# Delta rule: the triangular solve folded into state and output tables

### What does this kernel compute?

```python
def step(S, inp):
    qt, kt, vt, at, bt = inp
    v_hat = jnp.einsum('bij,bi->bj', S, kt)
    err = vt - v_hat
    S = at[:, None, None] * S + bt[:, None, None] * (kt[:, :, None] * err[:, None, :])
    o = jnp.einsum('bij,bi->bj', S, qt)
    return (S, o)
_, O = lax.scan(step, S0, (Q, K, V, alpha, beta))
```

### Which lines change?

The inverse is no longer formed. A table `folded` of 24 rows (16 of K_OUT, 8 of MIX) by 8 columns is multiplied from the right by the inverse through back substitution, column 7 first: each column is the sum of the columns from it on, times weights of -beta and the decayed products of keys. The scan then applies K_OUT and MIX to the error itself, in four steps. GpSimd makes all 15 row products and K_OUT, VectorE puts the row sums of the next unit between the folds, ScalarE copies the folded tables into the record (449 numbers a chunk, 513 before). In the scan GpSimd writes its products once, and TensorE adds all 24 of them.

```diff
-SOLVE, MIX = 0, CHUNK * CHUNK
-K_IN = MIX + CHUNK * CHUNK
-K_OUT = K_IN + CHUNK * HD
-Q_IN = K_OUT + CHUNK * HD
+K_OUT = 0
+MIX = K_OUT + CHUNK * HD
+FOLDED = MIX + CHUNK * CHUNK
+K_IN = FOLDED
+Q_IN = K_IN + CHUNK * HD
...
 # delta_chunks, SyncE: stores of a unit
                         sp.wait_ge(in_ready, number * 2 + 2)
-                        sp.wait_ge(solve_copied, number * 2 + 2)
-                        sp.wait_ge(k_out_ready, number + 1)
-                        sp.wait_ge(mix_ready, number + 1)
+                        sp.wait_ge(decay_copied, number + 1)
+                        sp.wait_ge(fold_copied, number + 1)
...
 # delta_chunks, GpSimd
+                def k_out(unit):
                     pool.wait_ge(g_step, (unit + 1) * C)
+                    if unit >= 1:
+                        pool.wait_ge(fold_copied, unit * RUNS)
+                    nc.gpsimd.tensor_tensor(folded[:, :, 0:HD].rearrange("p m i s -> p m s i"), by_chunk(kq[:, unit % 2, 0]),
+                                            g[:, unit % 2, :, C, 1:].unsqueeze(3).broadcast_to([P, N, C, HD]), ALU.mult).then_inc(k_out_ready, 1)
...
+                for unit in range(UNITS):
+                    multiply_rows(unit)
+                    k_out(unit)
+                    inputs(unit)
...
 # delta_chunks, ScalarE: of each unit
                     if unit + 1 < UNITS:
                         turn(unit + 1)
-                        bank(unit + 1)
...
+                    act.wait_ge(weights_ready, unit + 1)
+                    nc.scalar.activation(weights[:].rearrange("p n s t -> p n (s t)")[:, :, 0:C * C:C + 1], beta, ACT.Copy).then_inc(diagonal_ready, 1)
...
+                    act.wait_ge(fold_step, (unit + 1) * FOLDS)
+                    for run in range(RUNS):
+                        at = slice(run * CHUNKS, (run + 1) * CHUNKS)
+                        nc.scalar.activation(record[:, run, :, 0:FOLDED], folded[:, at].rearrange("p m r s -> p m (r s)"), ACT.Copy).then_inc(fold_copied, 1)
...
 # delta_chunks, VectorE
+                def fold(unit, s):
...
+                    out = folded if last else fold_terms
+                    nc.vector.tensor_tensor(out[:, :, :, s:], folded[:, :, :, s:],
+                                            weights[:, :, s, s:].unsqueeze(2).broadcast_to([P, N, ROWS, C - s]), ALU.mult).then_inc(fold_step, 1)
+
+                def fold_sum(unit, s):
+
+                    dve.wait_ge(fold_step, unit * FOLDS + 2 * (C - 1 - s))
+                    nc.vector.tensor_reduce(folded[:, :, :, s], fold_terms[:, :, :, s:], AX.X, ALU.add).then_inc(fold_step, 1)
...
                 for unit in range(UNITS):
-                    row_sums(unit)
-                    k_out(unit)
-                    invert(unit)
-                    mixes(unit)
-                    if unit + 1 < UNITS:
+                    more = unit + 1 < UNITS
+                    tables(unit)
+                    if more:
                         decays(unit + 1)
+                    for s in range(C - 1, -1, -1):
+                        fold(unit, s)
+                        if more:
+                            row_sum(unit + 1, 2 * (C - 1 - s))
+                        if s < C - 1:
+                            fold_sum(unit, s)
+                        if more and s >= 1:
+                            row_sum(unit + 1, 2 * (C - 1 - s) + 1)
...
 # delta_recurrence
-        STEP = 6
+        STEP = 4
...
-                        for e in range(FOLD):
-                            mm = nc.tensor.matmul(sums[:, 0:COLUMNS], c["identity"][:], o_halves[:, slot, e].rearrange("p m q -> p (m q)"),
-                                                  start=e == 0, stop=e == FOLD - 1)
+                        for e in range(HD + C):
+                            mm = nc.tensor.matmul(sums[:, 0:COLUMNS], c["identity"][:], o_terms[:, slot, e].rearrange("p m j t -> p (m j t)"),
+                                                  start=e == 0, stop=e == HD + C - 1)
...
-                            each = o_terms[:, m % 2].rearrange("p j t e -> p (j t) e")
-                            nc.gpsimd.tensor_tensor(o_halves[:, slot, :, m].rearrange("p e q -> p q e"), each[:, :, 0:FOLD], each[:, :, FOLD:],
-                                                    ALU.add).then_inc(o_halves_ready, 1)
...
                         elif at == 2:
-                            ins = product(u_terms[:, m % 2, js], table[:, SOLVE:SOLVE + C * C], error[:, m % 2, js], C, C)
-                        elif at == 3:
-                            ins = nc.vector.tensor_reduce(u[:, m % 2, js], u_terms[:, m % 2, js], AX.X, ALU.add)
-                        elif at == 4:
-                            ins = product(s_terms[:, m % 2, js, :, 0:C], table[:, K_OUT:K_OUT + C * HD], u[:, m % 2, js], HD, C)
+                            ins = product(s_terms[:, m % 2, js, :, 0:C], table[:, K_OUT:K_OUT + C * HD], error[:, m % 2, js], HD, C)
```

More of the change, by code:

```diff
@@ L1544, in delta_chunks @@
     C = CHUNK
+    ROWS = HD + C
     with Scope(nc, stage) as s:
@@ L1549, in delta_chunks @@
         g = s.sb("g", [P, 2, N, C + 1, C + 1])
-        solve = s.sb("solve", [P, 2, N, C, C])
         terms = s.sb("terms", [P, 3, N, C, HD])
-        own_terms = s.sb("own_terms", [P, 2, N, C, HD])
-        solve_terms = s.sb("solve_terms", [P, N, C - 1, C - 1])
+        folded = s.sb("folded", [P, N, ROWS, C])
+        fold_terms = s.sb("fold_terms", [P, N, ROWS, C])
         record = s.sb("record", [P, RUNS, CHUNKS, RECORD])
         gram = s.ps("gram", [P, 2, N, C, C])
-        k_bank = s.ps("k_bank", [P, UNIT, HD])
+        weights = s.ps("weights", [P, N, C, C])
         k_loaded, q_loaded, ab_loaded = s.sem("k_loaded"), s.sem("q_loaded"), s.sem("ab_loaded")
[L1558 to L1561, removed]
+        turned, zeroed, g_step, negated = s.sem("turned"), s.sem("zeroed"), s.sem("g_step"), s.sem("negated")
+        terms_ready, terms_read = s.sem("terms_ready"), s.sem("terms_read")
+        low_ready, weights_ready, diagonal_ready = s.sem("low_ready"), s.sem("weights_ready"), s.sem("diagonal_ready")
+        k_out_ready, mix_ready, fold_step = s.sem("k_out_ready"), s.sem("mix_ready"), s.sem("fold_step")
+        fold_copied, decay_copied, in_ready = s.sem("fold_copied"), s.sem("decay_copied"), s.sem("in_ready")
         stored = [s.sem(f"stored{run}") for run in range(RUNS)]
@@ L1564, in delta_chunks @@
         rows = [(w, t) for t in range(C) for w in range(2) if w == 1 or t >= 1]
-        own_rows = [(0, 3), (1, 3), (0, 5), (1, 7)]
-        pool_rows = [row for row in rows if row not in own_rows]
-        POOLED, OWNED = len(pool_rows), len(own_rows)
         LOADS = B * PARTS * 16
-        SOLVED = 3 + 2 * (C - 1)
+        FOLDS = 2 * C - 1
         def places():
@@ L1578, in by_chunk @@
             return tile.rearrange("p (m u) i -> p m u i", u=C)
-        def row_product(engine, out, k, unit, w, t):
-            later = by_chunk(kq[:, unit % 2, w])[:, :, t].unsqueeze(2).broadcast_to([P, N, t + w, HD])
-            return engine.tensor_tensor(out[:, :, 0:t + w], by_chunk(k)[:, :, 0:t + w], later, ALU.mult)
         with nc.Block() as block:
@@ L1612, in _, with multiply_rows, inputs @@
             def _(pool):
[L1613 to L1617, removed]
+                def multiply_rows(unit):
+                    pool.wait_ge(turned, unit * 2 + 2)
+                    for k, (w, t) in enumerate(rows):
+                        number = unit * len(rows) + k
                         if number >= SLOTS:
                             pool.wait_ge(terms_read, number - SLOTS + 1)
-                        row_product(nc.gpsimd, terms[:, number % SLOTS], kq[:, unit % 2, 0], unit, w, t).then_inc(terms_ready, 1)
+                        later = by_chunk(kq[:, unit % 2, w])[:, :, t].unsqueeze(2).broadcast_to([P, N, t + w, HD])
+                        nc.gpsimd.tensor_tensor(terms[:, number % SLOTS, :, 0:t + w], by_chunk(kq[:, unit % 2, 0])[:, :, 0:t + w], later, ALU.mult
+                                                ).then_inc(terms_ready, 1)
+                def k_out(unit):
                     pool.wait_ge(g_step, (unit + 1) * C)
+                    if unit >= 1:
+                        pool.wait_ge(fold_copied, unit * RUNS)
+                    nc.gpsimd.tensor_tensor(folded[:, :, 0:HD].rearrange("p m i s -> p m s i"), by_chunk(kq[:, unit % 2, 0]),
+                                            g[:, unit % 2, :, C, 1:].unsqueeze(3).broadcast_to([P, N, C, HD]), ALU.mult).then_inc(k_out_ready, 1)
+                def inputs(unit):
                     for run in range(RUNS):
@@ L1639, in turn @@
                             act.wait_ge(in_ready, (unit - 1) * RUNS * 2)
-                            act.wait_ge(own_ready, (unit - 1) * OWNED)
+                            act.wait_ge(k_out_ready, unit - 1)
                         nc.scalar.activation(kq[:, unit % 2, w].rearrange("p t i -> p i t"), raw[:, w], ACT.Copy).then_inc(turned, 1)
```

(102 more changed lines are left out.)

14 lines of the change are left out of this document (6 added, 8 removed).

### What did one profiled run look like?

The page is one execution under the profiler, slowest core; times in us unless marked ns, Lnnn a source line. Parts: engine busy times, 40 slices in busy tenths (PEclk is TensorE's granted clock), DMA queues, the critical chain, the costliest instruction groups (busy, mean ns, idle before and its releaser), DMA issues. The chain is left out here.

```text
span 5182.4 us, 68093 instructions
## 1 busy us (share of the span) xinstructions
PE 3695.5 (71%) x15374; PEld 1420.1 (27%) x15374; DVE 4091.0 (79%) x7784; ACT 3058.9 (59%) x4256; POOL 2570.1 (50%) x2075
## 2 busy tenths in 40 slices
PE   7984002222322697897679999999999999999568
PEld 3431001211212242343223333333333333333123
DVE  5535969999998455358789999999999999998352
ACT  5566212222221454245649898989989898999342
POOL 1000757777777101204626666666666666666312
PEclk9997556666666898999979999999999999999779
DMA  1015653333432200012431111111111111100300
GB/s 45 6 45 118 114 117 75 86 79 75 91 75 56 72 13 10 0 72 102 163 62 36 36 35 36 36 29 27 36 36 36 36 35 36 36 21 5 106 10 33
DMA packets 126542, 276.41 MB, mean 53 GB/s; under 512 B 41296, under 2 KB 70864, under 8 KB 117904
## 3 DMA queue, kind: packets, MB, share of 16 engines
q1 hardware_dynamic: 124208, 263.05, 21.4%
q10 hardware_dynamic: 1952, 9.18, 0.6%
HBM read 178.65 MB, written 93.36 MB: 52 GB/s over the span
## 5 line engine op out<-in xcount | busy, mean ns | idle before, releaser
L1027 POOL TENSOR_TENSOR att_heads_rest<-att_heads_probs,att_heads_high 128x576 f16<-128x576 f32 x1024 | 1393.1, 1361 | 830.9 <-ACT att_heads_high L1114 824.3
L1144 DVE TENSOR_REDUCE att_heads_maxima<-att_heads_peek 128x1 f32<-128x512 f32 x2048 | 1311.2, 680 | 94.2 <-PE att_heads_peek L1040 66.6
L1112 ACT ACTIVATE att_heads_probs<-att_heads_scores 128x1024 f32<-128x1024 f32 x1024 | 1073.4, 1048 | 242.3 <-PE att_heads_scores L1058 233.9
L1058 PE MATMUL att_heads_scores<-att_heads_q,att_heads_k 128*128 128x512 f16 (+1 forms) x4096 | 1065.4, 382 | 32.4 <-issue 20.6
L1114 ACT ACTIVATE att_heads_high<-att_heads_scores 128x1024 f16<-128x1024 f32 x1024 | 1074.5, 1049 | 0.0
L1164 DVE TENSOR_TENSOR att_heads_rest<-att_heads_probs,att_heads_high 128x448 f16<-128x448 f32 x1024 | 897.2, 877 | 58.2 <-POOL att_heads_rest L1027 43.8
L1843 PE MATMUL delta_scan_sums<-delta_scan_o_halves,main_identity 128*128 128x256 f32 x768 | 243.8, 491 | 956.1 <-POOL delta_scan_o_halves L1918 956.1
L1040 PE MATMUL att_heads_peek<-att_heads_k,att_heads_q 112*128 112x512 f16 x2048 | 684.2, 395 | 90.1 <-DVE att_heads_maxima L1144 48.3
L1058 PEld LDWEIGHTS att_heads_scores<-att_heads_q,att_heads_k 128*128 128x128 f16 (+1 forms) x4096 | 394.4, 98 | 455.7 <-ACT att_heads_high L1114 38.4
L1843 PEld LDWEIGHTS delta_scan_sums<-delta_scan_o_halves,main_identity 128*128 128x128 f32 x768 | 193.3, 257 | 1007.2 <-POOL delta_scan_o_halves L1918 969.4
L1074 PE MATMUL att_heads_out<-att_heads_high,att_heads_v_head 128*64 128x512 f16 x2048 | 418.2, 405 | 5.2 <-DVE att_heads_rest L1164 4.3
(11 more groups left out here) (245 smaller groups left out, 5043.1 us busy)
## 6 DMA issues: line engine op xcount, KB each, us to landing
delta_scan_record<-delta_record SPq DMA_DIRECT2D x64, 1026.0 KB, 10.9
att_heads_q<-att_hel SPq DMA_DIRECT2D x192, 128.0 KB, 3.1
att_heads_k<-att_hel SPq DMA_DIRECT2D x192, 128.0 KB, 3.3
delta_record<-delta_chunks_record SPq DMA_DIRECT2D x64, 256.5 KB, 4.8
att_hel<-att_hel_high SPq DMA_DIRECT2D x32, 512.0 KB, 4.4
att_hel<-att_hel_rest SPq DMA_DIRECT2D x32, 512.0 KB, 5.0
att_o<-att_heads_out_copy SPq DMA_DIRECT2D x256, 32.0 KB
att_out_parts<-att_o ACTq DMA_DIRECT2D x8, 1024.0 KB, 13.4
```

What stands on the lines that cost most here:

```text
L1027: nc.gpsimd.tensor_tensor(rest[:, step % 4, SPLIT:], probs[:, step % 4, SPLIT:], high[:, step % 4, SPLIT:], ALU.subtract).then_inc(rest_b_ ...
L1058: mm = nc.tensor.matmul(scores[:, step % 2, tokens(j)], k[0:rows, slot, number, tile * P:(tile + 1) * P], q[0:rows, slot, number, tokens(h ...
L1112: nc.scalar.activation(probs[:, step % 4], scores[:, step % 2], ACT.Exp, scale=LOGIT_SCALE).then_inc(probs_ready, 1)
L1144: nc.vector.tensor_reduce(maxima[:, m:m + 1], peek[:, m % 2], AX.X, ALU.max).then_inc(peek_read, 1)
```

### How fast was the old version?

| | |
|---|---|
| measured, median of 3 | 5188.1 us (5178.03 to 5193.08) |
| profiled execution: its time, its span | 5184.21 us, 5182.4 us |
| chunk stage: first to last issue of a record's store | 569.7 to 714.9 us |
| scan: 720 to 1690 us, busy VectorE / ScalarE / GpSimd / TensorE | 900.66 / 197.11 / 721.97 / 243.84 us |
| granted TensorE clock in the scan | 0.61 of full speed |
| scan, GpSimd a chunk: state terms, u terms, adding of halves | 1177, 681, 1001 ns |
| scan, TensorE L1843: 768 instructions | 243.8 us busy, 491 ns mean |

### What was predicted before the run?

The prediction took the scan to be bound by VectorE, whose six steps a chunk run back to back. From 5188 us it took 200 for the solve steps and added 133 for the tables: 5121 us, range 5085 to 5170.

### Faster or slower?

The kernel now needs 1.6% less time.

| | before | after |
|---|---|---|
| median | 5190.59 us (5178.03 to 5195.21, 4 runs) | 5103.89 us (5101.19 to 5107.83, 4 runs) |
| ratio, with its 95% interval | | 0.9837 (0.9818 to 0.9856) |
| span of the profiled execution | 5182.4 us | 5101.2 us |
| first issue of a record's store | 569.74 us | 626.20 us |
| first operation of the scan on VectorE | 720.8 us | 858.5 us |

A forecast was written before the change was run, and what follows sets the result against it.

The forecast's parts named there:

- the two solve steps: VectorE's chain in the scan: removing them frees 0.78 us a chunk, about 200 us over 256 chunks.
- GpSimd's third operation: Scan: it goes too, but GpSimd was never the limit, nor is it at 1.86 us a chunk after.
- The tables lose about 133 us: Chunk tables ahead of the scan: the last unit's store lands near 852 us instead of 719, costing about 133 us.
- The ring of one unit: Chunk tables: folds with row sums, stores, load and turn form a closed ring, 48 + 2 + 17 + 19, about 87 us for 42.
- The first store: Chunk tables: the first store of a record moves from 570 to about 617 us.
- The sum, 5188 - 200 + 133: Whole kernel: the scan's gain of 200 us and the tables' loss of 133 us together give 5121 us.
- The way to slower: Scan: TensorE's doubled sum lasts 23.6 us, ScalarE's decay waits about 7 us in 32 rounds, near 5350 us; slower 0.08.

### Why was the prediction right, and where it was off?

The change is faster, by 86.7 us of the medians (5190.59 to 5103.89 us; the forecast was 5121, within 5085 to 5170), because it takes 243 us out of the scan and puts 138 us into the tables ahead of it. Of the 243 us, 200 us are the two solve steps (product with the inverse and its sum) that VectorE no longer does in each chunk, and 39 us are waits at the head of its loop, which the forecast had not counted.

1. *The two solve steps free 0.78 us of VectorE's chain in each of 256 chunks, about 200 us.* Right, and shown: with two steps of the same size put back, whose result nobody reads, the scan took 910.9 us instead of 711.1, 199.8 us more, and the whole kernel 5299.7 us. A step here can be priced by the distance between starts in the timeline (1202.64 to 1203.42 in the kernel before), since VectorE runs without gaps; the mean lengths of its operations overlap and would have given 1.12 us (2 lanes of 277 and 283 ns).

2. *GpSimd's third operation was never the limit.* True of the kernel before, where VectorE needed 3.51 us a chunk, but not of a scan of 2.73 us: with the adding of halves put back on GpSimd the scan took 24.4 us longer and the kernel 5114.7 us. So moving it to TensorE is no term of its own in the sum, but without it a tenth of the scan's gain would not have come. The expectation for that run, 45 to 70 us, added up mean lengths (1.18, 0.68 and 1.00 us) that in fact overlap a little: GpSimd's own period was 2.73 to 2.97 us.

3. *The tables lose about 133 us.* They lost 137.7 us (the scan's first operation moved from 720.8 to 858.5 us). The ring of one unit, which is folds with row sums, copy, stores, load and turn, was forecast at 48 + 2 + 17 + 19, about 87 us, and is 86.4 us, with 48.0 us for the folds and row sums, 16.75 us for the stores and 19.81 us from the load to the end of the turn. The first store came at 626.2 us and not at about 617: most of these 9 us are one short operation of VectorE that took 8.93 us (last section). With SyncE's loads issued ahead of the stores the scan began 27 us earlier and the kernel took 5078.8 us, so the loads' place in the ring is the cause of that part. The rest was read from the timeline and not taken away in a run: with the loads ahead VectorE still waited 15.81 us in a unit for GpSimd, which waited 6.09 and 5.14 us for the stores to land, and VectorE was busy for 223.31 us in the tables (524 to 858 us) instead of 162.58 (525 to 720 us in the kernel before).

4. *The sum, 5188 - 200 + 133.* Its first term was mis-sized: the scan gained 243.3 us, not 200. Nearly all of the missing 43 us are 39.1 us of waits for issue (time in which an engine waits for nothing that the profile shows), 2.6 us at each of 15 returns to the head of VectorE's loop, which stood in the trace of before and which the sum left as they were; another 2.8 us are a shorter first wait for the values. The waits hung on the loop's instructions: with the loop filled up to its old 309 instructions they did not come back (5105.1 us), with the same loop moved by 28 instructions to its old place as well they did, 44.0 us in 15 waits, and the kernel took 5144.9 us. The shorter program of the tables ahead of the loop moved it, and the shorter loop alone was enough too: with the changed scan on the old tables, at the old place, there were none. The instruction transfers tell the same: 57 packets in the scan before, 3 with the filled-up loop at the new place, 72 with it at the old one. The Trainium skill says, on the page "Runtime: NRT & Kernel Launch", section "Instruction fetch mechanics", that a taken branch whose target isn't in the window of instructions at hand forces a fetch before execution can go on; the traces agree so far that such a wait came with each return and with those transfers, 2.6 us in the kernel before and 2.9 us where the loop was moved back. That the window is what decides between the two places was not shown, and only these two were tried. The sum also put nothing for the rest of the kernel, which gave back 24.4 of the 105.6 us that the changed kernel was ahead at the end of the scan. That the forecast came within 17 us is partly luck: 43 us gained beyond it in the scan stood against 5 us lost beyond it in the tables and 24 us lost behind the scan.

5. *The way to slower: TensorE's doubled sum would hold up ScalarE.* It did not happen. 48 instructions took 12.92 us and not 23.6, against a round of 21.8 us, because the mean length of 491 ns counts overlapping instructions; busy time, 317 ns each before and 269 ns after, was the better measure. The granted clock in the scan rose from 0.61 to 0.76, a mixture of the two levels of 1.2 and 2.4 GHz: TensorE now works 413.50 of 732 us there instead of 243.84 of 970. How much of the 48 ns the clock gave was not taken apart.

### What carries over to other kernels?

Price a step on an engine without gaps by the distance of starts, never by mean lengths, which overlap. When work moves out of a serial scan into a parallel stage ahead of it, follow that stage's whole ring (compute, copy, store, next load, turn), for a store that now waits for the last operation of a unit can take back much of the gain: here the tables took back 138 of 243 us, and the order of loads and stores in one queue was worth 25 us. The waits for issue at the head of the loop belonged to the code's length and place here, and came and went with 28 instructions ahead of it, so count such waits as their own term.

### What did the runs show of the hardware that was not expected?

A loop of VectorE with 309 instructions cost 44 us over its 15 returns at one place in the program and almost nothing 28 instructions earlier; in the kernel before, at the first of these places, it was 39 us.

One operation of VectorE on 16 elements a partition took 8.93 us, while the first unit of the new tables was worked on, with no wait ahead of it in the program. In the kernel before it takes 182 ns; in all six kernels with the new tables it took 8.9 us. It is the first of eight on the decays, which took 10.87 us after and 2.12 us before; it ended at 575.06 us, when a run of GpSimd's operations ended at 575.01:

```profile
566.13 10.87 DVE L1687 TENSOR_TENSOR delta_chunks_g<-delta_chunks_g,delta_chunks_ab 128x16 f32<-128x16 f32 x8
...
570.01 2.12 DVE L1680 TENSOR_TENSOR delta_chunks_g<-delta_chunks_g,delta_chunks_ab 128x16 f32<-128x16 f32 x8
...
572.40 2.61 POOL L1614 TENSOR_TENSOR delta_chunks_terms<-delta_chunks_kq 128x256 f32<-128x256 f32 x3
```

The first and the last line are of the changed kernel, the one between of the kernel before. That GpSimd held the operation up is not shown.

A stage that nobody touched became longer. The table has the time of the head attention, from its first product of keys and queries (`att_heads_peek`) to the start of its last product with the values (`att_heads_out`), and how long TensorE waited for issue ahead of the products with the values:

| kernel | TensorE's sums a round | head attention | TensorE's wait for issue |
|---|---|---|---|
| before | 12 | 2244.0 us | 0.8 us |
| after, with the adding of halves on GpSimd | 12 | 2247.3 us | none |
| after | 24 | 2257.8 us | 10.8 us |
| after, VectorE's loop filled up to 309 instructions | 24 | 2258.0 us | 11.8 us |
| the same, the loop 28 instructions later | 24 | 2257.5 us | 11.1 us |
| after, with two steps put back into the scan | 24 | 2257.7 us | 11.2 us |
| after, with SyncE's loads ahead of the stores | 24 | 2261.0 us | 11.5 us |
| the old tables with the new scan | 24 | 2257.3 us | 11.7 us |

The eight traces divide by the number of sums on TensorE: its longer program goes with 10 to 17 us in a later stage, and TensorE's own waits for issue there are 10 to 12 us longer. GpSimd's program divides them the same way, since it has the adding of halves where TensorE has 12 sums. VectorE's program is ruled out: with its loop filled up and 28 instructions later, the loop has the length and the place of before, and the stage is as long as after the change. This accounts for the kernel with the halves put back losing 24.4 us in the scan and only 11 in all, and, with the last sum that runs alone after the scan (13.33 us instead of 7.27), for most of the distance between 105.6 us at the end of the scan and 81.2 at the end. That it is the place of TensorE's instructions, as with VectorE's loop, would fit, and wasn't tried: no run moved TensorE's program by itself.
